# A second adjacency layer with 512-column products and its bias added on GpSimd

**Profiler page.** How to read it: one execution, slowest core, us unless ns; L and a number is a source line. 1 busy time by engine, 2 the same in 40 slices (tenths; PEclk the granted TensorE clock), 3 DMA queues, 4 the chain that set the end, 5 groups by cost and what they waited for, 6 DMA issues and landing times.

```text
span 2238.6 us, 42716 instructions
## 1 busy us (share of the span) xinstructions
PE 2217.5 (99%) x13735; PEld 1962.7 (88%) x13735; DVE 1717.0 (77%) x3452; ACT 880.2 (39%) x1148; POOL 302.3 (14%) x357
## 2 busy tenths in 40 slices
PE   9999999999999999999999999999999999999998
PEld 6999998999988888888888888888888888888887
DVE  7878778999876666666667767677777777778887
ACT  6444447777720000000013444444444444443432
POOL 5000002555500000000000000000000000002221
PEclk9999999999999999999999999999999999999999
DMA  4544443555310000000103554555455545456664
GB/s 142 178 152 152 152 148 117 173 174 179 120 45 15 20 10 19 10 19 10 71 0 111 171 190 165 195 167 174 162 180 175 165 162 172 163 180 221 216 211 137
DMA packets 66173, 292.29 MB, mean 131 GB/s; under 512 B 7344, under 2 KB 24112, under 8 KB 66096
## 3 DMA queue, kind: packets, MB, share of 16 engines
q1 hardware_dynamic: 55408, 281.60, 38.0%
q10 hardware_dynamic: 10688, 9.83, 1.3%
HBM read 284.59 MB, written 6.82 MB: 130 GB/s over the span
## 4 chain that ended last, share of the span: by engine, by line
PE 95%; DVE 3%; issue 1%; ACT 1%; DMA 0%; POOL 0%; ACTq 0%; DVEq 0%; POOLq 0%
PE bank L1449 31%; PE bank L1483 27%; PE bank L1494 20%; PE bank L1479 7%; PE bank L1480 7%; PE bank L1535 1%; DVE LO L981 1%; PE bank L1509 0%; PE bank L1603 0%; PE bank L1564 0%; DVE RAW L973 0%; DMA R<-in_lin_wt 0%; ACT H L699 0%; DVE H L1112 0%; DVE RAWX L973 0%
## 5 line engine op out<-in xcount | busy, mean ns | idle before, releaser
L1449 PE MATMUL bank<-EHI,H 128*128 128x512 f32 x1664 | 521.1, 394 | 0.5 <-DVE ELO L1294 0.5
L1304 DVE SCALAR_TENSOR_TENSOR ACC<-bank,NODE,ACC 128x256 f32<-128x256 f32 x806 | 353.5, 480 | 176.4 <-PE bank L1449 160.7
L1449 PEld LDWEIGHTS bank<-EHI,H 128*128 128x128 f32 x1664 | 312.6, 188 | 74.1 <-DVE ACC L1304 1.0
L568 POOL TENSOR_TENSOR RSTD<-VE,HALF 128x1 f32 (+1 forms) x130 | 130.4, 1003 | 1782.6 <-DVE VE L1029 1782.6
L1494 PE MATMUL bank<-H,LO 128*128 128x256 f32 (+1 forms) x2704 | 359.0, 283 | 0.3 <-DVE LO L981 0.3
L1494 PEld LDWEIGHTS bank<-H,LO 128*128 128x128 f32 x2704 | 339.0, 189 | 5.3 <-DVE LO L981 0.8
L1483 PE MATMUL bank<-H,HI 128*128 128x512 f32 x1352 | 333.7, 396 | 0.7 <-DVE H L1119 0.7
L1483 PE MATMUL bank<-LOW_HIGH,HI 128*128 128x512 f32 x1352 | 331.0, 394 | 0.7 <-DVE LOW_HIGH L1119 0.7
L606 ACT ACTIVATE HI<-RAW 128x1664 fp32r<-128x1664 f32 x156 | 248.5, 1593 | 209.0 <-PE bank L1483 132.5
L1449 PE MATMUL bank<-ELO,H 128*128 128x512 f32 x832 | 327.3, 393 | 0.0
L1479 PE MATMUL bank<-H,HI 128*128 128x258 f32 (+1 forms) x1326 | 325.1, 286 | 0.5 <-ACT HI L606 0.5
(11 more groups left out here) (178 smaller groups left out, 2549.2 us busy)
## 6 DMA issues: line engine op xcount, KB each, us to landing
RAW<-in_adjb SPq DMA_DIRECT2D x156, 832.0 KB, 4.5
RAWX<-in_adjb SPq DMA_DIRECT2D x52, 832.0 KB, 4.4
RAWY<-in_adjb SPq DMA_DIRECT2D x52, 832.0 KB, 4.6
RAWZ<-in_adjb SPq DMA_DIRECT2D x52, 832.0 KB, 4.5
EW<-in_e_w SPq DMA_DIRECT2D x16, 512.0 KB, 3.5
adj_top<-X ACTq DMA_DIRECT2D x26, 128.0 KB, 4.4
XL<-adj_top SPq DMA_DIRECT2D x26, 128.0 KB, 4.2
out<-XL ACTq DMA_DIRECT2D x26, 128.0 KB, 2.5
```

What stands on the lines that cost most here:

```text
L568: nc.gpsimd.tensor_tensor(column(RSTD, k.t), column(VE, k.t), HALF[:, 0:1], ALU.pow).then_inc(rstd_done, 1)
L1304: nc.vector.scalar_tensor_tensor(out=ACC[:, t, :], in0=source, scalar=column(NODE[:, t, :], 2 * i + k), in1=ACC[:, t, :], op0=ALU.mult, op ...
L1449: mm = nc.tensor.matmul(psum, lhs(l, a), rhs(r, a), start=a == 0 and i == 0, stop=a == C - 1 and i == 2)
```

**Old kernel.**

| what | value |
|---|---|
| time, median of 3 (lowest to highest) | 2245.58 us (2243.62 to 2247.33) |
| time of the profiled execution | 2240.39 us |
| its span | 2238.6 us |
| PE busy | 2217.5 us (99%) |
| DVE busy | 1717.0 us (77%) |
| ACT busy | 880.2 us (39%) |
| POOL busy | 302.3 us (14%) |
| mean granted TensorE clock | 0.999 |

**Task.**

```python
h = jnp.maximum(_layernorm(x, axis=-1), 0.0)
# second layer, cut to what the kernel computes when no row has over 700 neighbours
new_adj = tanh(adj * adj) where adj > 0
h2 = tanh(h @ W_proj + b_proj)
x = x + relu(new_adj @ (h2 @ W_gcn) + b_gcn)
```

**Patch.** In the second layer, high·high and high·low become one 512-column matmul, which writes the two halves of a PSUM bank. ScalarE copies the second half to CROSS, GpSimd adds the bias to CROSS in place, and VectorE adds the first half and CROSS. VectorE does the sums of the previous tile behind the low part of the current tile's second half, and cuts the turned row before the next tile's first low part. ScalarE makes the normalised row behind the next high part. TensorE turns the row at block 6 of the second high half, where it did so between the halves.

```diff
@@ gpsimd
+                    if p == LAYER1:
+                        pool.wait_ge(cross_ready, past(p, AFTER) + k.t + 1)
+                        nc.gpsimd.tensor_tensor(CROSS[:, :], CROSS[:, :], BIAS[:, :], ALU.add).then_inc(biased, 1)
                     pool.wait_ge(ve_done, n + 1)
@@ scalar, step
                         if old:
+                            cross(p, k.prev())
                             squashed(p, k.next(), 0)
-                            row(p, k.prev())
                         hi(p, k.next(), 0)
                         if old:
+                            row(p, k.prev())
                             turned(p, k.prev())
@@ scalar, into_layer2
                     prev = LAST.prev()
+                    cross(LAYER1, prev)
                     row(LAYER1, prev)
...
                     cut_turned(FIRST_CUTS, HB)
+                    cross(LAYER1, LAST)
                     row(LAYER1, LAST)
@@ vector, sums
-                        nc.vector.tensor_tensor(SUM[:, :], main_of(k.s), BIAS[:, :], ALU.add).then_inc(biased, 1)
...
+                    if p == LAYER1:
+                        dve.wait_ge(biased, t + 1)
+                    else:
+                        dve.wait_ge(cross_ready, past(p, AFTER) + t + 1)
                     nc.vector.tensor_tensor(SUM[:, :], main_of(k.s), CROSS[:, :], ALU.add).then_inc(sum_ready, 1)
@@ vector, into_layer2
+                    lo(LAYER1, LAST, 1)
                     sums(LAYER1, prev)
-                    lo(LAYER1, LAST, 1)
@@ vector, step
+                    if p == LAYER1 and old:
+                        lo(p, k, 1)
                     if old:
                         sums(p, k.prev())
...
-                    if p == LAYER2 or old:
+                    if p != LAYER1 and (p == LAYER2 or old):
                         lo(p, k, 1)
                     if new:
                         squared(p, k.next(), 1)
...
+                    if p == LAYER1 and old:
+                        turned(p, k.prev())
                     if new:
                         lo(p, k.next(), 0)
...
-                    if old:
+                    if old and p != LAYER1:
                         turned(p, k.prev())
@@ tensor, part
-                        if p <= LAYER1:
-                            w = F + 2 if p == LAYER0 else F
+                        if p == LAYER0:
+                            w = F + 2
                             nc.tensor.matmul(pacc[s][:, 0:w], lhs, H[:, b, 0:w], start=begin, stop=False)
                             mm = nc.tensor.matmul(pacc[s][:, 0:F], lhs, lo_of(b), start=False,
                                                   stop=end and j == HB - 1)
                         else:
                             mm = nc.tensor.matmul(pacc[s][:, :], lhs, both_parts(p, b), start=begin,
                                                   stop=end and j == HB - 1)
@@ tensor, step
-                    if p == LAYER1 and beyond(k.t):
-                        turn(p, k.prev())
...
-                    part(p, k, 1, False)
+                    part(p, k, 1, False, {6: lambda: turn(p, k.prev())} if p == LAYER1 and beyond(k.t) else {})
```

More of the change, by code:

```diff
@@ L292, in build @@
         L3 = (LAYER3A, LAYER3B, LAYER3C)
-        AFTER = (LAYER2, LAYER3A, LAYER3B, LAYER3C)
+        AFTER = (LAYER1, LAYER2, LAYER3A, LAYER3B, LAYER3C)
         E_GROUPS = K // 2
@@ L916, in step @@
                         weights_hi(p)
-                    if p in AFTER and p != LAYER3C and beyond(k.t - 1):
+                    if p in (LAYER2, LAYER3A, LAYER3B) and beyond(k.t - 1):
                         next_high(p, k.prev().prev())
@@ L994, in sums @@
                     nc.vector.reciprocal(RDEG[:, :], RDEG[:, :]).then_inc(rdeg_kept, 1)
-                if p <= LAYER1:
-                    dve.wait_ge(lo_used, PRIME + 2 * (n + 1))
+                if p == LAYER0:
                     if p == LAYER0:
+                        dve.wait_ge(lo_used, PRIME + 2 * (n + 1))
                         dve.wait_ge(rdeg_kept, t + 1)
@@ L1001, in sums @@
                                                        in1=X[:, t, 0:F], op0=ALU.mult, op1=ALU.add).then_inc(sum_ready, 1)
-                    else:
-                        nc.vector.tensor_tensor(SUM[:, :], main_of(k.s), BIAS[:, :], ALU.add).then_inc(biased, 1)
-                        dve.wait_ge(biased, t + 1)
-                        nc.vector.scalar_tensor_tensor(out=X[:, t, 0:F], in0=SUM[:, :], scalar=0.0, in1=X[:, t, 0:F],
-                                                       op0=ALU.max, op1=ALU.add).then_inc(sum_ready, 1)
                     dve.wait_ge(sum_ready, n + 1)
                 else:
-                    dve.wait_ge(cross_ready, past(p, AFTER) + t + 1)
+                    if p == LAYER1:
+                        dve.wait_ge(biased, t + 1)
+                    else:
+                        dve.wait_ge(cross_ready, past(p, AFTER) + t + 1)
                     nc.vector.tensor_tensor(SUM[:, :], main_of(k.s), CROSS[:, :], ALU.add).then_inc(sum_ready, 1)
                     dve.wait_ge(sum_ready, n + 1)
-                    if p == LAYER2:
+                    if p <= LAYER2:
                         nc.vector.scalar_tensor_tensor(out=X[:, t, 0:F], in0=SUM[:, :], scalar=0.0, in1=X[:, t, 0:F],
@@ L1678, in high_high @@
                             nc.tensor.matmul(pacc[0][:, 0:F], HI[:, q, j * P:(j + 1) * P], hi_of(q * HB + j),
-                                             start=q == 0 and j == 0, stop=False)
+                                             start=q == 0 and j == 0, stop=q == 1 and j == HB - 1)
                     def high_low(q, j0, j1):
@@ L1683, in high_low @@
                             pe.wait_ge(split_lo, q * HB + j + 1)
-                            mm = nc.tensor.matmul(pacc[0][:, 0:F], HI[:, q, j * P:(j + 1) * P], lo_of(q * HB + j),
-                                                  start=False, stop=q == 1 and j == HB - 1)
+                            mm = nc.tensor.matmul(pacc[0][:, F:2 * F], HI[:, q, j * P:(j + 1) * P], lo_of(q * HB + j),
+                                                  start=False, stop=q == 1 and j == HB - 1, skip_group_check=True)
                         if j1 == HB:
```

**Forecast.** VectorE was to become the bound: 9.74 + 0.3 (turned row) + 0.2 (addition), about 10.24 us a tile, 0.34 us x 25 or 8 us slower, plus perhaps 1 us for the chain; predicted 2253 us, between 2239 and 2268.

**After the run.** Change in run time: +1.0%.

The changed kernel takes 2268.22 us (median of 4, 2265.89 to 2269.26), the one before 2245.51 us: slower by 22.7 us, ratio 1.0103, 95% interval 1.0091 to 1.0116. The profiled execution took 2268.89 us, its span is 2267.1 us.

A forecast was written before the change was run, and what follows sets the result against it.

The forecast's parts named there:

- VectorE is close behind TensorE and becomes the bound: Second layer: VectorE's unchanged 9.74 us a tile replaces TensorE's 9.90 us as bound; at most 4 us could be gained.
- TensorE saves 0.3 us a tile, as 512-column products are shorter than pairs of 256: Second layer's high products: 0.012 us x 26, about 0.3 us a tile, 7 to 8 us over 25 tiles.
- VectorE waits about 0.3 us a tile for the turned row: Second layer, before the turned row's cut: making, turning and copying takes 2.1 us behind one 1.8 us square; VectorE stands 0.3.
- GpSimd's addition costs 0.2 us a tile, 5 us in 25 tiles, as a wait of the sum: Second layer's sums: the 128x256 addition may end after the low part that should hide it; 0.2 us a tile.
- The longer chain into the next layer: At the passage from the second layer into the next: may cost 1 us.

**Why the forecast of a slower kernel was right, and its size three times too small.**

The forecast was 2253 us, between 2239 and 2268; measured were 2268.22 us. The main cause is GpSimd's addition: without it (the bias left out) the changed kernel takes 2250.22 us, so it costs 18.0 of the 22.7 us. Of these, some 6 us are one stop at the second tile, where the addition stands in GpSimd's queue behind a long power. Some 11 us are spent tile after tile: while the addition runs, VectorE's cut of the low part takes 2.42 us, and with the addition left out it takes 1.88. That the kernel gets slower does not rest on the addition alone: without it, it takes 2250.22 us where the kernel before took 2246.27.

- *VectorE is close behind TensorE and becomes the bound.* Right. Its list took 9.74 us in one tile and 9.81 in the next, where TensorE's tile took 9.90; the forecast went by the 9.74 alone. After the change TensorE waits in 23 tiles for the row that it turns, and the tile takes 10.63 us.
- *TensorE saves 0.3 us a tile, as 512-column products are shorter than pairs of 256.* Wrong, 0.13 us was there. With the addition left out and the turned row cut late, as before, the tile takes 9.77 us and TensorE shows no wait in it. I had divided the time between weight loads, 0.235 us a pair of 256-column products against 0.223 us for one of 512 columns. But in these traces a weight load runs ahead of its matmul, and behind the 512-column products the first low matmul starts later after its load (0.23 us where it was 0.12). By matmul starts a half takes 3.12 us instead of 3.15. In whole, that kernel gained 2.7 us: 2243.62 against 2246.27 us.
- *VectorE waits about 0.3 us a tile for the turned row.* Right. The waits are 0.16 and 0.36 us in turn, and the overlap with the square before is lost. With the addition out of the way, putting VectorE's cut of the turned row back behind the next low part takes 10.08 us a tile to 9.77, and 2250.22 us to 2243.62.
- *GpSimd's addition costs 0.2 us a tile, 5 us in 25 tiles, as a wait of the sum.* This step failed, in kind and in size: the addition cost 18.0 us. In the steady tiles the sum does not wait. The low part on VectorE, which begins 0.18 us behind the addition, grows from 1.88 to 2.42 us, 0.54 us a tile, 11 us in 20 tiles. The trace before held the sign: a 128x32 addition on GpSimd took 1.53 us beside a full VectorE (456.62 to 458.15) and ended 0.1 us behind VectorE's cut of a low part (456.16 to 458.05). Near the end of the layer, at 612.78 us, the same addition took 0.25 us while VectorE stood idle. I read the 1.53 us as slowness of GpSimd and did not ask what VectorE pays when GpSimd begins first. The page "SBUF — State Buffer" of the Trainium skill, section "Who interferes with whom", states that a VectorE instruction with two SBUF inputs contends with a GpSimd instruction that reads SBUF, and that issue order decides who blocks. Both instructions here are of that kind, and the 0.54 us agree, as do the 0.64 us that the sum waits for GpSimd when the low part begins first.
- *One missed term.* At the second tile the power for DINV (6.03 us) stood ahead of the addition in GpSimd's queue, and the addition began only at its end (395.20 us). The power cost nothing while nobody waited for GpSimd there; now VectorE waited 5.1 us. With DINV moved to the end of the layer the kernel takes 2261.65 us: 6.6 us of the 22.7, or 5.6 by the traces from the first tile on.

The costs don't simply add. With the addition left out, putting the cut of the turned row back gained 6.6 us; with the addition in place it gains 3.5 (2264.72 us), because the low part then begins before the addition and the sum waits 0.64 us for GpSimd. The longer chain into the next layer, which I priced at 1 us, was not isolated. In the traces the last two small products of the layer lie 9.97 us apart, where it was 8.33, but from the last of them to the end the changed kernel took 1610.79 us and the one before 1612.15, so little is left of that. The forecast's own sum (0.34 us in 25 tiles is 8.5 us, and 1 us for the chain) gives 2255 us and not 2253, which changes none of this.

**What to carry to other kernels.**

Work moved to an idle GpSimd need not be free for a full VectorE: where VectorE's instruction reads two SBUF tensors, ask what each loses in either order, and look for short GpSimd instructions that last as long as their VectorE neighbour. When an engine gets an instruction that others wait for, read the whole queue of that engine, also the one-off work in the first tiles. And measure a gain of TensorE over the whole tile, from matmul start to matmul start, not between weight loads of a stretch.

**What the runs showed that was not expected.**

GpSimd's 128x256 addition takes 0.72 us beside an idle VectorE. Beside a busy one it took 0.85 to 0.91 us in the steady tiles of the changed kernel, 1.15 to 1.48 us there with the cut of the turned row put back, and up to 2.40 us in the first tile. GpSimd's power of 128x26 took 4.50 us before, 6.03 us after and 4.50 us at the end of the layer; what lengthened it was not tested.

The spans of the two profiled executions differ by 28.5 us, the medians by 22.7. The profiled execution of before was, with 2240.39 us, 5 us under its median. Its mean granted clock was 0.999; of 19 later executions of the same kernel the two with 0.999 took 2240.53 and 2241.02 us, and the 17 with 0.996 to 0.998 took 2243.04 to 2248.56. TensorE's clock differs between the two profiled executions in the first tiles of the second layer. Windows of TensorE, before and after: stretch, its length, busy time and matmuls, granted clock, DMA share, GB/s.

```profile
360.00:410.00 50.00, 46.57 (x383) 1.00 0.46 152
```

```profile
360.00:410.00 50.00, 41.53 (x213) 0.86 0.35 117
```

Part of this stretch ran at 1.2 GHz after (the granted clock was 0.50 from 365 to 370 us), none of it before in this execution; TensorE had stood 1.01 us and 0.45 us shortly before, as it did in the kernel before (1.00 and 0.45 us), where the clock held. All four experiments show 0.86 to 0.93 there too. No run was made on this. From the small product of the first tile to the end, the two profiled executions differ by 21.5 us (1879.59 against 1858.07), and the other 7.0 of the 28.5 lie ahead of it; so the 22.7 us are accounted for without that stretch to within about 1 us.
